# Eight-head attention: the masks as the stationary operand, the values streamed

### What does this kernel compute?

```python
node_feats = (x @ W.T + b).reshape(num_nodes, num_heads, half)      # 4096 x 8 x 16
logit_parent = (node_feats * a[None, :, :half]).sum(axis=-1)
logit_child = (node_feats * a[None, :, half:]).sum(axis=-1)
attn_logits = logit_parent[:, None, :] + logit_child[None, :, :]
attn_logits = jax.nn.leaky_relu(attn_logits, 0.2)
attn_logits = jnp.where(jnp.abs(adj_matrix)[..., None] != 0.0, attn_logits, 0.0)
attn_probs = jax.nn.softmax(attn_logits, axis=1)
out = jnp.einsum('ijh,jhc->ihc', attn_probs, node_feats)
```

### What was edited?

The roles of the two operands are swapped in the head's product: each 128 x 128 piece of the mask is loaded as the stationary operand, 8 for a tile, and the head's 102 value columns stream through each of them. The sums then come out with the parents on the partitions, four groups of 102 columns in each of two banks. So the copy by ScalarE and the transposes on TensorE are dropped, and VectorE reads the heads' banks directly, with the reduction that it applied to the joined banks, at tile 20. The padding of the value table is dropped, and VectorE's ring of masks has 8 slots in place of 4.

```diff
-                s.did(dve.memset(tab["VH_run"][:, T * H * PARTS * 2 * G1:], 0.0))
...
-    RING_ACT, RING_DVE = 8, 4
+    RING_ACT, RING_DVE = 8, 8
...
-    MOVE_AT, EDGES_MOVED_AT, JOIN_AT, JOINED_AT = 12, EDGES_FROM - 1, 18, 24
+    MOVE_AT, EDGES_MOVED_AT = 20, EDGES_FROM - 1
...
-    FIN, FINISH_FROM = 10, JOINED_AT
+    FIN, FINISH_FROM = 10, 24
...
-        head = sb("head", [HCOLS, CH])
...
-                            if j == MOVE_AT and (h > 0 or q > 0):
-                                move_head(H * q + h - 1, (h - 1) % 2)
...
-                def move_join(n, h):
-                    dve.wait_ge(joined, n + 1)
+                def move_head(n, h):
+                    dve.wait_ge(act_used, len(BY_ACT) * (n + 1))
                     for b in range(IT // JT):
-                        last = dve.tensor_reduce(U[:, JT * b:JT * (b + 1), h, :], kit.bank[6 + b][:, 0:JT * HCOLS]
+                        last = dve.tensor_reduce(U[:, JT * b:JT * (b + 1), h, :], kit.bank[2 * (h % 2) + b][:, 0:JT * HCOLS]
                                                  .rearrange("p (i k c) -> p i c k", i=JT, k=PARTS), AX.X, ALU.add)
-                    last.then_inc(join_moved, 1)
+                    last.then_inc(head_moved, 1)
...
-                def join(n):
-
-                    pe.wait_ge(head_moved, 2 * (n + 1))
-                    wait_past(pe, join_moved, n)
-                    for i in range(IT):
-                        last = pe.transpose(kit.bank[6 + i // JT][:, i % JT * HCOLS:(i % JT + 1) * HCOLS],
-                                            head[:, i * P:(i + 1) * P], kit.ident[0:HCOLS, 0:HCOLS])
-                    last.then_inc(joined, 1)
...
-                        wait_past(pe, head_moved, 2 * (n - 1))
+                        wait_past(pe, head_moved, n - 1)
                         for j in range(T):
                             slot, used, _ = place(h, j)
                             pe.wait_ge(pos_made, n * T + j + 1)
-                            for i in range(2):
-                                last = pe.matmul(kit.bank[2 * (h % 2) + i][:],
-                                                 tab["VH_run"][:, (j * H + h) * HCOLS:(j * H + h) * HCOLS + P],
-                                                 slot[:, 2 * i:2 * i + 2, :].rearrange("p a b -> p (a b)"),
-                                                 start=(j == 0), stop=(j == T - 1))
+                            for i in range(IT):
+                                last = pe.matmul(kit.bank[2 * (h % 2) + i // JT][:, i % JT * HCOLS:(i % JT + 1) * HCOLS],
+                                                 slot[:, i // 2, (i % 2) * P:(i % 2 + 1) * P], tab["VH"][:, j, h, :, :],
+                                                 start=(j == 0 and i % JT == 0), stop=(j == T - 1),
+                                                 skip_group_check=True)
                             last.then_inc(used, 1)
```

More of the change, by code:

```diff
@@ L962, in head_attention @@
     CHUNKS = N // CH
-    HALF = CH // 2
     BY_DVE = (1, 3, 6, 8, 10, 13, 15, 17, 20, 22, 24, 27, 29)
     BY_ACT = tuple(j for j in range(T) if j not in BY_DVE)
-    RING_ACT, RING_DVE = 8, 4
+    RING_ACT, RING_DVE = 8, 8
     LOADS = 4
@@ L969, in head_attention @@
     EDGES_FROM = 3
-    MOVE_AT, EDGES_MOVED_AT, JOIN_AT, JOINED_AT = 12, EDGES_FROM - 1, 18, 24
-    assert IT == H and 0 in BY_ACT and T - 1 in BY_ACT and MOVE_AT in BY_ACT
+    MOVE_AT, EDGES_MOVED_AT = 20, EDGES_FROM - 1
+    assert IT == H and 0 in BY_ACT and T - 1 in BY_ACT
     assert len(BY_ACT) * H % RING_ACT == 0 and len(BY_DVE) * H % RING_DVE == 0
@@ L977, in head_attention @@
     p_in = [kit.sem(f"p_in{i}") for i in range(2)]
-    compared, by_dve, pos_made, act_used, dve_used, head_moved, joined, join_moved, edges_done, edges_moved, fin = (
-        kit.sem("ha_" + n) for n in ("compared", "by_dve", "pos_made", "act_used", "dve_used", "head_moved", "joined",
-                                     "join_moved", "edges_done", "edges_moved", "fin"))
-    FIN, FINISH_FROM = 10, JOINED_AT
+    compared, by_dve, pos_made, act_used, dve_used, head_moved, edges_done, edges_moved, fin = (
+        kit.sem("ha_" + n) for n in ("compared", "by_dve", "pos_made", "act_used", "dve_used", "head_moved", "edges_done",
+                                     "edges_moved", "fin"))
+    FIN, FINISH_FROM = 10, 24
     with ExitStack() as own:
@@ L1025, in _ @@
             def _(act):
-                def move_head(n, h):
-                    act.wait_ge(act_used, len(BY_ACT) * (n + 1))
-                    wait_past(act, joined, n)
-                    for i in range(2):
-                        act.copy(head[:, i * HALF:(i + 1) * HALF], kit.bank[2 * (h % 2) + i][0:HCOLS, :]
-                                 ).then_inc(head_moved, 1)
                 def chunk(q):
@@ L1042, in chunk @@
                                            ).then_inc(compared, 1)
-                            if j == MOVE_AT and (h > 0 or q > 0):
-                                move_head(H * q + h - 1, (h - 1) % 2)
                 for q in range(CHUNKS):
                     chunk(q)
-                move_head(H * CHUNKS - 1, 1)
             @block.vector
@@ L1090, in finish @@
                     if n == 0:
-                        dve.wait_ge(join_moved, H * q + H)
+                        dve.wait_ge(head_moved, H * q + H)
                         dve.wait_ge(edges_moved, IT * q + IT)
@@ L1133, in chunk @@
                                     move_edges(IT * q + h - 1, (h - 1) % IT)
-                                if j == JOINED_AT:
-                                    move_join(H * q + h - 1, (h - 1) % H)
+                                if j == MOVE_AT:
+                                    move_head(H * q + h - 1, (h - 1) % H)
                             if q > 0 and h == 0 and j >= FINISH_FROM:
@@ L1143, in _ @@
                 move_edges(IT * CHUNKS - 1, IT - 1)
-                move_join(H * CHUNKS - 1, H - 1)
+                move_head(H * CHUNKS - 1, H - 1)
                 for n in range(FIN):
@@ L1189, in chunk @@
                                 edges(q, h, range(T * (j - EDGES_FROM) // span, T * (j + 1 - EDGES_FROM) // span))
-                            if j == JOIN_AT and (h > 0 or q > 0):
-                                join(n - 1)
                 for q in range(CHUNKS):
                     chunk(q)
-                join(H * CHUNKS - 1)
 def load_and_sort_edges(kit, x_in, edges, keys_dram, digits_dram):
@@ L1849, in second_part @@
         tab["VX"] = sb("VX", [P, T, PARTS, H, G1], BF16)
-        width = PARTS * 2 * G1
-        tab["VH_run"] = sb("VH", [P, T * H * width + P - width], BF16)
-        tab["VH"] = tab["VH_run"][:, 0:T * H * width].rearrange("p (t h k c) -> p t h k c", t=T, h=H, k=PARTS)
+        tab["VH"] = sb("VH", [P, T, H, PARTS, 2 * G1], BF16)
         with ExitStack() as tmp:
```

### What does the profiler show before the change?

How to read it: one execution, slowest core, us unless ns; L and a number is a source line. 1 busy time by engine, 2 the same in 40 slices (tenths; PEclk the granted TensorE clock), 3 DMA queues, 4 the chain that set the end, 5 groups by cost and what they waited for, 6 DMA issues and landing times. The chain is left out here.

```text
span 2299.0 us, 30834 instructions
## 1 busy us (share of the span) xinstructions
PE 1905.4 (83%) x11850; PEld 1161.2 (51%) x11850; DVE 1722.8 (75%) x4116; ACT 1076.8 (47%) x1160; POOL 261.8 (11%) x235
## 2 busy tenths in 40 slices
PE   0469999997799985499989998999999879988540
PEld 0246666664588873144444444444444456665430
DVE  8686777775799967778888888887978774545548
ACT  0344433431211114588878887888788524322000
POOL 0000000000000000000000000000000005687850
PEclk9879999997799997699999999999999969988675
DMA  6255665640100000400020002000000020000111
GB/s 214 46 119 119 136 148 117 134 110 1 38 28 20 11 6 3 174 19 19 19 92 19 19 19 92 19 28 19 19 19 19 1 65 5 4 6 5 5 4 37
DMA packets 59633, 113.78 MB, mean 49 GB/s; under 512 B 16436, under 2 KB 36700, under 8 KB 53215
## 3 DMA queue, kind: packets, MB, share of 16 engines
q0 software_dynamic: 10752, 35.14, 9.7%
q1 hardware_dynamic: 41064, 53.70, 7.4%
q10 hardware_dynamic: 7680, 23.07, 2.5%
HBM read 119.59 MB, written 25.85 MB: 63 GB/s over the span
## 5 line engine op out<-in xcount | busy, mean ns | idle before, releaser
L1040 ACT ACTIVATE ha_pos_act<-ha_p,t_steep_c 128x1024 fp8e4<-128x1024 f32 x608 | 674.4, 1145 | 170.4 <-PE bank L1182 164.6
L1182 PE MATMUL bank<-ha_pos_act,t_VH 128*128 128x512 fp8e4 x1216 | 364.2, 381 | 64.0 <-DVE ha_pos_act L1066 63.6
L1168 PE MATMUL bank<-t_VH,ha_adjT 128*128 128x408 bf16 x1024 | 362.2, 354 | 0.0
L1168 PE MATMUL bank<-t_VX,ha_adjT 128*128 128x408 bf16 x1024 | 344.4, 336 | 0.0
L510 PE MATMUL bank<-t_V,da_pos 128*128 128x387 bf16 x1024 | 336.3, 328 | 5.5 <-DVE da_neg L400 5.5
L510 PE MATMUL bank<-t_V,da_neg 128*128 128x387 bf16 x1024 | 337.4, 329 | 0.0
L1055 DVE TENSOR_SCALAR ha_pos_dve<-ha_p,t_neg_c 128x1024 fp8e4<-128x1024 f32 x416 | 312.7, 752 | 9.1 <-DMA ha_p<-p_rows 6.6
L1182 PE MATMUL bank<-ha_pos_dve,t_VH 128*128 128x512 fp8e4 x832 | 248.9, 381 | 11.3 <-DVE ha_pos_dve L1066 11.3
L1066 DVE TENSOR_TENSOR ha_pos_act<-ha_pos_act,ha_adjT 128x256 int32<-128x256 int32 x608 | 254.7, 423 | 2.0 <-DMA ha_adjT<-adjT_dram 2.0
L1182 PEld LDWEIGHTS bank<-ha_pos_act,t_VH 128*128 128x128 bf16 x1216 | 116.9, 97 | 168.7 <-DVE ha_pos_act L1066 69.5
L462 ACT ACTIVATE da_adjT<-bank 128x1024 fp8e4<-128x1024 bf16 x128 | 123.7, 1023 | 118.2 <-PE bank L498 118.2
(11 more groups left out here) (302 smaller groups left out, 2442.2 us busy)
## 6 DMA issues: line engine op xcount, KB each, us to landing
t_rows<-in_adj POOLq DMA_DIRECT2D x32, 1024.0 KB, 9.5
adjT_dram<-da_adjT ACTq DMA_DIRECT2D x16, 1024.0 KB, 10.4
ha_p<-p_rows SPq DMA_DIRECT2D x32, 512.0 KB, 3.7
ha_adjT<-adjT_dram SPq DMA_DIRECT2D x64, 256.0 KB, 6.4
digits_dram<-se_digits ACTq DMA_DIRECT2D x8, 512.0 KB, 6.0
ffn_digits<-digits_dram SPq DMA_DIRECT2D x8, 512.0 KB, 4.1
se_src<-in_L_ffn_edge_index SPq DMA_DIRECT2D x8, 256.0 KB, 3.8
se_dst<-in_L_ffn_edge_index SPq DMA_DIRECT2D x8, 256.0 KB, 4.7
```

Source lines behind the costliest of these rows:

```text
L1040: act.activation(slot[:].rearrange("p a b -> p (a b)"), prow[h % 2][:], ACT.Sigmoid, bias=tab["steep_c"][:, j, h:h + 1], scale=STEEP, satu ...
L1168: last = pe.matmul(kit.bank[4 + k][:, 0:PARTS * H * G1], adjT[q % 2][:, i // 2, j, (i % 2) * P:(i % 2 + 1) * P], cols, start=(j == 0), sto ...
L1182: last = pe.matmul(kit.bank[2 * (h % 2) + i][:], tab["VH_run"][:, (j * H + h) * HCOLS:(j * H + h) * HCOLS + P], slot[:, 2 * i:2 * i + 2, : ...
```

### How long did it take before?

| | before |
|---|---|
| median of 3 runs | 2299.33 us (2297.17 to 2300.01) |
| the profiled execution, time / span | 2300.82 / 2299.0 us |
| TensorE busy, whole span | 1905.4 us (83%) |
| VectorE busy, whole span | 1722.8 us (75%) |
| ScalarE busy, whole span | 1076.8 us (47%) |
| 992 to 1830 us, nearly all of the eight-head stage: TensorE / VectorE / ScalarE busy | 813.06 / 688.80 / 663.31 of 838 us |
| the same stretch: granted TensorE clock | 0.99 |
| TensorE's waits for masks, 1100 to 1800 us | 21.8 us in 43 waits |

### Did it help?

Change in run time: -3.3%.

The change makes the kernel faster: 2224.08 us (median of 3, 2219.98 to 2224.59) against 2299.33 us, a ratio of 0.967 with a 95% interval of 0.9648 to 0.9692.

A forecast was written before the change was run, and what follows sets the result against it. TensorE was taken to bound the eight-head stage, busy 813 of 838 us. Fewer streamed columns (-72 us) and no transposes (28 us) give 100 us, less 25 us for closing heads and waits: -75 us, 2224 us, range 2195 to 2282.

The forecast's parts named there:

- The main cause: Eight-head stage, mask products on TensorE: 816 columns streamed per mask tile in place of 1,024, -72 us over 1,024 tiles.
- The cost of a product: Head's mask product on TensorE: 42.5 ns plus about 2.5 ns if loads hide; eight take 0.36 us, not 0.43.
- The load as a limit: Mask products' weight loads: unable to follow another in under 56 ns, eight products take 0.45 us; 2306 us, slower 0.07.
- the strongest way to the other side: Eight-head stage: loads at 56 ns add 20 us, longer head-start waits, removed transposes don't cover it; 2306 us, slower 0.07.
- two loads recorded within 0.11 us: Sign from the earlier profile: two loads of 97 ns fit into 0.11 us, so a load seems to need far less than 42.5 ns.
- The transposes: Eight-head stage on TensorE: removing them saves 28 us in all, from 26.8 us for 248 of them.
- The wait at each head's start: While VectorE empties the adjacency banks: grows by some 0.3 us as TensorE drains its three ready tiles sooner.
- The three heads with closing arithmetic: Heads that also carry a chunk's closing arithmetic, some 10 us: VectorE's, and gain nothing.
- The loss inside the stage: Eight-head stage: 25 us of the 100 us do not arrive, for closing heads and longer head-start waits.

### Why was the prediction right?

The forecast was 2224 us, and 2224.08 were measured. The main cause is the one it named: TensorE streams 816 columns for a mask tile in place of 1,024. With everything else of the changed kernel kept and 128 columns streamed in place of 102, it took 2286.54 us, and 2224.08 with 102, so 62 of the 75 us hang on the columns.

- **The cost of a product** was forecast at 45 ns, with the weight load hidden: 44.6 ns were measured, and 56 ns with 128 columns. Eight take 0.36 us and a tile 0.72 us in place of 0.79; over 1,024 tiles that is the 72 us of the forecast. The Trainium skill, in the section "Wait — 56ns, not 53.3ns?" of the page "TensorE: Matmul & The Clock Gate", has N/2.4 GHz plus about 2.5 ns from start to start; the traces agree at 102 and at 128 columns. The same page's section "Back-to-back issue gap" puts a sustained stream of load and product pairs at 128 columns at about 81 ns; here the measurement decides, with 56 ns.
- **The load as a limit** was the strongest way to the other side: if loads could not follow each other in under 56 ns, eight products would take 0.45 us and the kernel 2306 us. At 102 columns eight products take 0.36 us, so the load does not bind. The forecast drew this from two loads recorded within 0.11 us. Those were loads of the same weights, a weak sign; but loads of different mask pieces can stand as close. After a wait the changed kernel's second load starts 15 ns behind the first, and the next ones 43 to 48 ns apart, as its products do. With 128 columns the later ones are 55 to 59 ns apart, again as the products: the products set the distance of the loads. The 15 us that the 2306 us had for longer waits stood on no row.
- **The transposes** were put at 28 us. With the copies and transposes alone left out the kernel took 2279.35 us, 20.5 less than before; in the traces the eight-head stage was 22.9 us shorter and the part behind it 4.0 us longer. Inside the stage the term was about 5 us too large: the busy time of the transposes was counted in full, but an ordinary head got only 0.7 us shorter (25.8 us in place of 26.5), not 0.87.
- **The wait at each head's start**, while VectorE empties the two banks of the adjacency products, was said to grow by 0.3 us. With the old product and no transposes it is 0.4 us (a head of 25.8 us less 32 tiles of 0.793), after the change 0.6 us (23.7 less 32 x 0.722). With a second pair of these banks, emptied at tile 12 in place of tile 2, heads took 23.1 us, so the wait is the banks'.
- **The three heads with closing arithmetic** (the steps by which VectorE ends a chunk) were said to be VectorE's and to gain nothing. The first half held: from one of VectorE's reductions to the next they take 32.4 us with the old product and no transposes, with 128 columns, with 102, with 4 or 8 slots in VectorE's ring and with two pairs of adjacency banks. The second half missed: before the change they took 33.6 us, of which 1.0 us is VectorE's wait for the transposes, and that wait is gone.
- **The loss inside the stage** was oversized: 25 us were set against 100 for the closing heads and the longer waits, and the stage came out 85.0 us shorter, not 75. The forecast's own two terms come to about 18 us (3 heads x 3.1 us and 29 x 0.3 us); the other 7 had no source. Measured, 28 waits that grew by 0.2 us are 6 us, and three closing heads that gained 1.2 us in place of 3.1 another 6; the rest is the transposes' shortfall.
- **Behind the stage** the forecast had no term, and there the trace shows 4.8 us more (462.3 against 457.5 us in unchanged code). The traces put it down to TensorE's clock. Windows of the kernel before, then of the kernel after, at the same distance from the end of the stage (us, busy and count of PE, PEld, DVE, ACT, POOL, then the granted clock, the DMA share and GB/s):

```profile
1900.70:1907.70 7.00, 5.48 (x22) 2.85 (x21) 6.62 (x18) 6.08 (x9) 4.46 (x5) 1.00 0.05 4
1907.70:1914.70 7.00, 7.00 (x39) 4.73 (x38) 2.93 (x12) 1.96 (x3) 5.48 (x6) 1.00 0.10 10
```

```profile
1815.00:1822.00 7.00, 5.48 (x20) 2.85 (x20) 6.62 (x18) 6.04 (x9) 4.46 (x5) 1.00 0.06 4
1822.00:1829.00 7.00, 7.00 (x19) 4.14 (x19) 2.94 (x12) 1.31 (x3) 5.48 (x6) 0.51 0.10 10
```

From 1822 us, and again from 1866 us, the kernel after runs 6.8 us at 0.50, the 1.2 GHz level, where the kernel before runs at 1.00. Behind the first of these stretches VectorE's same instructions come 3.6 us later, behind the second 6.7 us, and 2 us of that are made up towards the end. The kernels with 4 slots in VectorE's ring and with two pairs of adjacency banks have both stretches, and take 462.5 and 462.3 us; with the copies and transposes alone left out there is one, of 10.2 us, and 461.5 us. Why the clock fell in one kernel and not in the other is open: TensorE was busy 5.48 of 7 us ahead of the first stretch in both.

So the forecast's total owes part of its closeness to chance: the stage gained some 10 us more than said, the rest of the kernel gave about 5 back, and the profiled execution (2219.98) lies 4 us below the median.

### What carries over to other kernels?

Where one operand has 102 useful rows and the other 1,024, count the streamed columns both ways round: here stationary pieces of full width and a short stream beat a long stream through a part-filled array. The gain is the columns that are not streamed: with 128 useful rows a tile took 0.81 us against 0.79, no gain at all. Check that a product's stream covers its weight load, as 42.5 ns did here. The output may also come out in the layout that the next step wants, which removes a copy and a transpose. Take the price of such a product from start-to-start distances, never from its duration (209 ns for a cost of 45). Then see which heads or stages another engine already sets: those gain only a little, and once TensorE is faster, look for a bank that it and VectorE must hand over: a second pair of them took another 34.5 us off this kernel.

### What did the runs show of the hardware?

A new 128 x 128 fp8 stationary operand for each 102-column product costs 2 ns beyond the stream. After a wait, eight loads take 0.38 us, the second 15 ns behind the first and the others 43 to 48 ns apart, and eight products 0.53 us, about what they take in full flow (0.52).

TensorE's clock fell around the closings, where VectorE's arithmetic leaves TensorE waiting for masks. Windows of the changed kernel at the first closing (us, busy and count of PE, PEld, DVE, ACT, POOL, then the granted clock, the DMA share and GB/s):

```profile
1155.00:1161.00 6.00, 6.00 (x83) 4.55 (x82) 6.00 (x11) 5.04 (x5) 0.00 (x0) 1.00 0.46 172
1161.00:1167.00 6.00, 3.84 (x45) 2.02 (x42) 6.00 (x9) 3.11 (x4) 0.00 (x0) 0.98 0.00 0
1167.00:1173.00 6.00, 5.48 (x36) 3.09 (x36) 6.00 (x10) 3.17 (x3) 0.00 (x0) 0.50 0.21 73
1173.00:1179.00 6.00, 3.63 (x42) 2.78 (x41) 6.00 (x13) 2.30 (x2) 0.00 (x0) 0.78 0.04 14
1179.00:1185.00 6.00, 6.00 (x76) 4.52 (x74) 6.00 (x15) 4.61 (x5) 0.00 (x0) 0.88 0.01 3
```

From 1161 to 1167 us TensorE is busy 3.84 of 6 us, and in the next window it runs at 0.50, the 1.2 GHz level, where eight products take 0.86 us in place of 0.52:

```profile
1167.69 0.86 PE L1160 MATMUL bank<-t_VH,ha_pos_dve 128*128 128x102 bf16 x8 [0.52 <-DVE ha_pos_dve L1053]
```

What such a stretch costs depends on who waits. At the second closing of the changed kernel the clock was at 0.50 from 1368.1 us for 3.4 us, inside the closing head, where VectorE sets the pace; the closing head and the one behind it take TensorE 56.2 us together. At the third closing it was at 0.50 for as long from 1576.4 us, in the head behind, and the two heads take 57.8 us: 1.6 us for 3.4 us at the lower level. The same busy share does not always bring the fall: with two pairs of adjacency banks TensorE was busy 3.95 of 6 us in the first closing, and the clock stayed at 1.00.

The kernel before has a stretch of 3.4 us at 0.50 behind each of its three closings (the mean is 0.73 from 1198 to 1204 us); the changed kernel has one behind the first and the third. So the clock in the stage is at most some 2 us of the 85 that the change gains there.
